# The state of a selective scan in PSUM in place of SBUF, and scan ticks interleaved with ranking pieces

### What is the reference?

```python
def reference(x, txt, ...):
    h = _L0_tok_ref(x, W)                      # patches, rfft, linear: 1,024 tokens of width 64 per batch entry
    h = jnp.concatenate([h, txt], axis=1)      # 4 x 1,152 x 64
    h = h + _L0_attn_ref(_layernorm(h), ...)   # the selective scan
    h = h + _L0_ffn_ref(_layernorm(h), ...)    # product-key memory and attention
    return h

# the scan (d = n = 64), over 1,152 positions
lam = jnp.exp(jnp.einsum('bld,nd->blnd', jax.nn.sigmoid(u @ W_lam.T + b_lam), -8.0 * jax.nn.softplus(A)))
bu = jnp.einsum('bln,bld->blnd', b, u) * jnp.sqrt(1.0 - lam ** 2 + 1e-06)
_, h = jax.lax.associative_scan(combine, (lam, bu), axis=1)     # h_t = lam_t * h_(t-1) + bu_t
y = jnp.einsum('bln,blnd->bld', c, h)
return jax.nn.gelu(skip, approximate=False) * y @ W_out.T

# the memory: 8 heads, the 16 best of 64 keys on each of two sides, the 16 best of their pairs
scores, idx = jax.lax.top_k(sim, 16)
final_scores, pk_idx = jax.lax.top_k(score, 16)
final_scores = jax.nn.softmax(final_scores, axis=-1)
k = jnp.einsum('bnhk,bnhkd->bnhd', final_scores, keys_table[ind])
v = jnp.einsum('bnhk,bnhkd->bnhd', final_scores, values_table[ind])
# then causal attention of every head over these k and v, and the product with Wo
```

### What does the change do?

The arrays for the unit's state (`v_r`, `hs_r`) go. Units 0 to 127 build, scale and scan their state in place in one of two PSUM banks, the third bank of `wide` and `acc`; units from 128 on use the third bank of `wide` alone. The lag between the steps of a unit falls: in the early units build and scale are in one tick, scan and read in the next; in the later ones all four are in one tick. The rings for `b` and `c` are filled together, and `b_ring` moves into the arena. As the PSUM banks have other users, TensorE waits for the scan of the next batch entry before it scores the last tile of one, the scan of an entry from the third on waits for that tile, and the dense heads wait for the first 128 units. On VectorE, scan ticks and ranking pieces become generators that yield after each operation or group that is waited for, and `in_turn` takes from each by turns; the wait for a ranking result stands behind the yield. In a period the first dense tick now comes first, and `gap(i)` (which holds the halving at L1325 and the attention's small steps) comes behind the ranking pieces rather than ahead of them. The other ranking helpers change only from `after(...)` to `yield from after(...)`.

```diff
@@ -36,8 +36,9 @@
 CHUNKS = 3
 CH = LEN // CHUNKS
 UNITS = CHUNKS * PAIRS
-LAG = 5
+LAG = 3
 CY_SLOTS = 3
+EARLY_UNITS = 4 * PAIRS
 HEADS = 8
 KEYS = 64
 TOP = 16
@@ -340,6 +341,8 @@
         acc = ps("acc", [P, 512])
         bc_d = nc.dram_tensor("bc_rows", [2, 4, COPIES, PAIRS, CH], F32).ap()
         wide_flat = wide[:].rearrange("p a b -> p (a b)")
+        state_late = wide[:, 2, 0:CH]
+        state_early = (state_late, acc[:, 0:CH])
 
 
         ident = sb("ident", [P, P])
@@ -384,14 +387,14 @@
         xn_t, gate = xn_gate[0:DIM, :], xn_gate[DIM:P, :]
         carry = sb("carry", [P, PAIRS])
 
-        arena = sb("arena", [P, 13 * CH])
+        arena = sb("arena", [P, 12 * CH])
         x2 = arena[:, 0:64 * VARS].rearrange("p (t v) -> p t v", v=VARS)
 
         def ring(first, n):
             return [arena[:, (first + i) * CH:(first + i + 1) * CH] for i in range(n)]
 
-        lam_r, v_r, z_r, hs_r, cy_r = ring(0, 3), ring(3, 3), ring(6, 2), ring(8, 2), ring(10, CY_SLOTS)
-        b_ring = sb("b_ring", [P, 2, 2, CH])
+        lam_r, z_r, cy_r = ring(0, 3), ring(3, 2), ring(5, CY_SLOTS)
+        b_ring = arena[:, 8 * CH:].rearrange("p (a b c) -> p a b c", a=2, b=2)
         c_ring = sb("c_ring", [P, 2, 2, CH])
 
...
 
-            kept, b_next, c_next, part_next = [0], [0], [0], [0]
+            kept, next_pair, part_next = [0], [0], [0]
             pairs = ALL_CHUNKS * PAIRS // 2
 
             def scan_tick(j):
 
-                while b_next[0] < pairs and SCAN_AT[2 * b_next[0]] <= j + 2 and 2 * b_next[0] // PAIRS < kept[0]:
-                    pair = b_next[0]
+                while next_pair[0] < pairs and SCAN_AT[2 * next_pair[0]] <= j + 2 and 2 * next_pair[0] // PAIRS < kept[0]:
+                    pair = next_pair[0]
                     sync.wait_ge(bc_stored, 4 * 16 * (2 * pair // PAIRS + 1))
                     ring_free(sync, bu_ready, 2 * pair - 2)
                     spread_rows(b_ring, b_in, 0, pair)
-                    b_next[0] += 1
-                while c_next[0] < pairs and SCAN_AT[2 * c_next[0]] + 1 <= j:
-                    pair = c_next[0]
                     ring_free(sync, cy_ready, 2 * pair - 2)
                     spread_rows(c_ring, c_in, 1, pair)
-                    c_next[0] += 1
+                    next_pair[0] += 1
 
             def dense_tick(x):
...
@@ -1036,41 +1036,75 @@
                     dve.wait_ge(convolved, TAPS * n + TAPS)
                     plain(dve)
 
+            def state_of(u):
+
+                return state_early[u % 2] if u < EARLY_UNITS else state_late
+
+            def state_in(u):
+
+                n, slots = u // PAIRS, 2 if u < EARLY_UNITS else 1
+                b = u // UNITS
+                if u % UNITS == 0 and b > 1:
+                    dve.wait_ge(wide_use.drained, wide_use.after(("turned", TILES * (b - 1) - 1, HEADS - 1)))
+                dve.wait_ge(b_in[u // 2 % 2], 16 * (u // 4 + 1))
+                ring_free(dve, cy_ready, u - slots + 1)
+                nc.vector.tensor_tensor(state_of(u), b_ring[:, u // 2 % 2, u % 2, :], u_t[:, n % 2, :],
+                                        ALU.mult).then_inc(bu_ready, 1)
+
+            def state_scaled(u):
+
+                dve.wait_ge(bu_ready, u + 1)
+                dve.wait_ge(z_ready, u + 1)
+                nc.vector.tensor_tensor(state_of(u), z_r[u % 2], state_of(u), ALU.mult).then_inc(scaled, 1)
+
+            def state_scan(u):
+
+                n, p = divmod(u, PAIRS)
+                dve.wait_ge(scaled, u + 1)
+                dve.wait_ge(lam_ready, u + 1)
+                start = 0.0
+                if n % CHUNKS:
+                    start = carry[:, p:p + 1]
+                    dve.wait_ge(carried, u - PAIRS + 1)
+                nc.vector.tensor_tensor_scan(state_of(u), lam_r[u % 3], state_of(u), start,
+                                             ALU.mult, ALU.add).then_inc(scanned, 1)
+
+            def state_out(u):
+
+                p = u % PAIRS
+                dve.wait_ge(scanned, u + 1)
+                nc.vector.tensor_copy(carry[:, p:p + 1], state_of(u)[:, CH - 1:CH]).then_inc(carried, 1)
+                dve.wait_ge(c_in[u // 2 % 2], 16 * (u // 4 + 1))
+                ring_free(dve, y_summed, u - CY_SLOTS + 1)
+                nc.vector.tensor_tensor(cy_r[u % CY_SLOTS], state_of(u), c_ring[:, u // 2 % 2, u % 2, :], ALU.mult
+                                        ).then_inc(cy_ready, 1)
+
             def scan_tick(j):
 
-                u = unit_at(j, 1)
-                if u is not None:
-                    n = u // PAIRS
-                    dve.wait_ge(b_in[u // 2 % 2], 16 * (u // 4 + 1))
-                    ring_free(dve, scanned, u - 2)
-                    nc.vector.tensor_tensor(v_r[u % 3], b_ring[:, u // 2 % 2, u % 2, :], u_t[:, n % 2, :],
-                                            ALU.mult).then_inc(bu_ready, 1)
-                u = unit_at(j, 4)
-                if u is not None:
-                    p = u % PAIRS
-                    dve.wait_ge(scanned, u + 1)
-                    nc.vector.tensor_copy(carry[:, p:p + 1], hs_r[u % 2][:, CH - 1:CH]).then_inc(carried, 1)
-                    dve.wait_ge(c_in[u // 2 % 2], 16 * (u // 4 + 1))
-                    ring_free(dve, y_summed, u - CY_SLOTS + 1)
-                    nc.vector.tensor_tensor(cy_r[u % CY_SLOTS], hs_r[u % 2], c_ring[:, u // 2 % 2, u % 2, :], ALU.mult
-                                            ).then_inc(cy_ready, 1)
-                u = unit_at(j, 2)
-                if u is not None:
-                    dve.wait_ge(bu_ready, u + 1)
-                    dve.wait_ge(z_ready, u + 1)
-                    nc.vector.tensor_tensor(v_r[u % 3], z_r[u % 2], v_r[u % 3], ALU.mult).then_inc(scaled, 1)
-                u = unit_at(j, 3)
-                if u is not None:
-                    n, p = divmod(u, PAIRS)
-                    dve.wait_ge(scaled, u + 1)
-                    dve.wait_ge(lam_ready, u + 1)
-                    start = 0.0
-                    if n % CHUNKS:
-                        start = carry[:, p:p + 1]
-                        dve.wait_ge(carried, u - PAIRS + 1)
-                    ring_free(dve, cy_ready, u - 1)
-                    nc.vector.tensor_tensor_scan(hs_r[u % 2], lam_r[u % 3], v_r[u % 3], start,
-                                                 ALU.mult, ALU.add).then_inc(scanned, 1)
+                new, old = unit_at(j, 1), unit_at(j, 2)
+                new_early = new is not None and new < EARLY_UNITS
+                old_early = old is not None and old < EARLY_UNITS
+                if new_early:
+                    state_in(new)
+                    yield
+                if old_early:
+                    state_scan(old)
+                    yield
+                if new_early:
+                    state_scaled(new)
+                    yield
+                if old_early:
+                    state_out(old)
+                    yield
+                if new is not None and not new_early:
+                    state_in(new)
+                    yield
+                    state_scaled(new)
+                    yield
+                    state_scan(new)
+                    yield
+                    state_out(new)
+                    yield
 
             def dense_tick(x):
...
@@ -1094,9 +1128,10 @@
             def scan_ticks(items):
                 for what, a in items:
                     if what == "s":
-                        scan_tick(a)
+                        yield from scan_tick(a)
                     else:
                         gate_rows(a)
+                    yield
 
             def out_of_scan(n, part):
 
@@ -1117,8 +1152,10 @@
             def after(ins):
 
                 ranked[0] += 1
+                mine = ranked[0]
                 ins.then_inc(rank_step, 1)
-                dve.wait_ge(rank_step, ranked[0])
+                yield
+                dve.wait_ge(rank_step, mine)
                 plain(dve)
 
             groups = range(2 * HEADS)
...
             def find_a(g, k):
                 if dense_tile(g) and k == 0:
                     by_side = [P, 2, len(DENSE_HEADS), KEYS]
-                    after(nc.vector.tensor_tensor(
+                    yield from after(nc.vector.tensor_tensor(
                         apart[:].rearrange("p d s k -> p s d k"),
                         sims[:].rearrange("p (s h) k -> p s h k", s=2)[:, :, dense_two, :],
                         top_v[:].rearrange("p (s h) j -> p s h j", s=2)[:, :, dense_two, 0:1].broadcast_to(by_side),
...
+                yield from after(pairs(cand[:], top_v[:, 0:HEADS, :], top_v[:, HEADS:, :]))
 
             def pair_rows(g, k):
-                after(pairs(cand_i, top_i[:, 0:HEADS, :], idx1[:]))
-                after(nc.vector.tensor_copy(
+                yield from after(pairs(cand_i, top_i[:, 0:HEADS, :], idx1[:]))
+                yield from after(nc.vector.tensor_copy(
```

(52 more changed lines are left out.)

3 lines of the change are left out of this document (2 added, 1 removed).

### What does the profiler show before the change?

One profiled execution on the slowest core, in us unless ns is written; L12 is line 12 of the kernel. 1 busy time (PEld: TensorE's weight loads), 2 busy tenths in 40 slices (PEclk: granted clock), 3 DMA queues, 4 the chain that ended last, 5 costly groups with the idle time before them and its releaser, 6 DMA issues.

```text
span 5378.4 us, 65538 instructions
## 1 busy us (share of the span) xinstructions
PE 3517.8 (65%) x15800; PEld 2195.5 (41%) x15800; DVE 3580.8 (67%) x12857; ACT 2956.7 (55%) x7782; POOL 3849.6 (72%) x3654
## 2 busy tenths in 40 slices
PE   4234455557768857677778857677778746567656
PEld 2122233334445434444445534344445534344445
DVE  5687768887887687767777687767877755412211
ACT  4357545665564465575574565575575534434443
POOL 0377777777766677777777677777777777777774
PEclk6555565568868868868878868868878968878766
DMA  5244334342332343242242343242242212212111
GB/s 124 69 118 126 97 93 113 101 117 76 94 92 77 97 116 89 85 125 73 86 115 77 95 119 90 85 120 80 82 118 68 65 55 67 62 57 67 58 52 30
DMA packets 219534, 474.57 MB, mean 88 GB/s; under 512 B 76996, under 2 KB 89988, under 8 KB 218116
## 3 DMA queue, kind: packets, MB, share of 16 engines
q0 software_dynamic: 116736, 239.31, 15.8%
q1 hardware_dynamic: 102422, 231.08, 15.8%
HBM read 450.06 MB, written 20.05 MB: 87 GB/s over the span
## 4 chain that ended last, share of the span: by engine, by line
DVE 30%; POOL 23%; PE 17%; issue 15%; ACT 13%; DMA 2%; DVEq 1%; SPq 1%; POOLq 0%; ACTq 0%
POOL rows L692 23%; ACT rows L843 7%; DVE arena L1072 4%; PE small L1594 4%; DVE arena L1061 2%; DVE arena L1055 2%; PE acc L1492 2%; DVE hot_f L1243 2%; PE s_bank L1504 2%; DVE e_ring L1082 2%; PE wide L1562 2%; DVE rows L1325 1%; PE wide L1429 1%; PE wide L1571 1%; DVE arena L1046 1%
## 5 line engine op out<-in xcount | busy, mean ns | idle before, releaser
L692 POOL DMA_INDIRECT rows<-in_tables,row_i x3648 | 3849.2, 1055 | 1470.4 <-issue 1468.3
L843 ACT ACTIVATE rows<-rows,weight 128x128 f32<-128x128 f32 x3648 | 1088.5, 389 | 307.3 <-DMA rows<-in_tables,row_i 307.0
L1504 PE MATMUL s_bank<-turned_parts,select 128*128 128x384 bf16 x1920 | 487.8, 369 | 303.9 <-ACT e_ring L787 302.9
L1594 PE MATMUL small<-rows,ident 128*128 128x128 f32 x3648 | 645.6, 351 | 45.7 <-DVE rows L1325 45.2
L1594 PEld LDWEIGHTS small<-rows,ident 128*128 128x128 f32 x3648 | 629.8, 267 | 74.5 <-issue 73.3
L1492 PE MATMUL acc<-e_ring,t_ring 128*128 128x384 f32 x1280 | 614.0, 565 | 9.7 <-issue 8.5
L1325 DVE TENSOR_TENSOR rows<-rows 128x1024 f32<-128x1024 f32 x228 | 277.8, 1218 | 488.8 <-ACT rows L843 488.5
L1571 PE MATMUL wide<-ident,prob 128*128 128x128 f32 x1440 | 280.9, 340 | 487.3 <-ACT prob L829 486.7
L1562 PE MATMUL wide<-k_t,q_t 64*128 64x512 f32 (+3 forms) x960 | 465.3, 604 | 105.1 <-issue 99.7
L1082 DVE SCALAR_TENSOR_TENSOR e_ring<-m_bank,e_ring 128x384 f32<-128x384 f32 x640 | 351.5, 549 | 229.5 <-PE m_bank L1515 97.1
L1515 PE MATMUL m_bank<-turned_parts,select 128*128 128x384 bf16 x640 | 233.2, 364 | 398.4 <-DVE e_ring L1082 397.1
(11 more groups left out here) (180 smaller groups left out, 5517.6 us busy)
## 6 DMA issues: line engine op xcount, KB each, us to landing
b_ring<-bc_rows SPq DMA_DIRECT2D x192, 384.0 KB
c_ring<-bc_rows SPq DMA_DIRECT2D x192, 384.0 KB
rows<-in_tables,row_i POOLq DMA_INDIRECT x3648
t_ring<-in_dense_tables SPq DMA_DIRECT2D x160, 256.0 KB
bc_rows<-bc_f SPq DMA_DIRECT2D x48, 384.0 KB
arena<-in_x SPq DMA_DIRECT2D x11, 1024.0 KB, 11.7
arena<-in_x SPq DMA_DIRECT2D x3, 896.0 KB
out<-out_s SPq DMA_DIRECT2D x36, 32.0 KB
```

The lines of the kernel that those rows point to most:

```text
L692: nc.gpsimd.indirect_dma_start(rows[:, i % SLOTS, j, :], None, tables, bass.IndirectOffsetOnAxis(ap=row_i[:, g % AHEAD, at:at + 1], axis=0 ...
L843: last = nc.scalar.mul(rows[:, at, j, :], rows[:, at, j, :], weight[:, g % AHEAD, h, j:j + 1])
L1504: mm = nc.tensor.matmul(s_bank[:, 0:CH], select[:, c, :], turned_parts[:, n % 2, d, i, :], start=(i == 0), stop=(i == 2))
L1594: mm = nc.tensor.matmul(small[:, 0:ROW], ident[:], rows[:, slot(g, h), j, :], start=(j == 0), stop=(j == FOLDED - 1))
```

### How fast was the old version?

| | |
|---|---|
| median of 3 runs | 5380.38 us (5379.39 to 5384.63) |
| profiled execution | 5380.23 us, span 5378.4 us |
| GpSimd busy | 3849.6 us (72%) |
| VectorE busy | 3580.8 us (67%) |
| TensorE matmuls busy | 3517.8 us (65%) |
| ScalarE busy | 2956.7 us (55%) |
| mean granted TensorE clock | 0.749 of full speed |
| chain that ended last | VectorE 30%, GpSimd 23%, TensorE 17%, issue 15%, ScalarE 13% |

### Did it help?

The edit saved 2.5% of the run time.

The changed kernel took 5248.49 us (median of 4 runs, 5245.9 to 5252.48) against 5381.1 us before: a ratio of 0.9753, 95% interval 0.9736 to 0.977, or 133 us less. The forecast was 5,268 us.

What follows compares the result with a forecast made beforehand. The prediction took GpSimd's gathers to bound the kernel: of 166 us that scans cost them about 142 us goes, and 80% of that, 114 us, arrives, for 5,268 us, range 5,205 to 5,350.

Steps and rivals of the forecast that it cites:

- GpSimd, which issues the gathers, holds the kernel: Whole kernel: 3,648 gathers at 1.055 us plus about 0.30 us between two make 4,943 of the 5,378 us.
- A VectorE operation with two SBUF inputs holds a gather that begins under it: Gathers under VectorE operations: two SBUF inputs cause the excess over 0.94 us, about 405 us; a PSUM operand avoids it.
- About 142 us of gather time goes: Gathers during scans: with scaling, scan and read given a PSUM operand, about 0.86 of 166 us goes.
- the forecast had 166: Gathers before 4,100 us: scans cost 0.061 us on each of 2,715, 166 us in all.
- the square of an operation's length: Unit's four long VectorE operations: a gather's wait grows with length squared, so 0.22 of 1.53 stays, from the first multiplication.
- 80% of the gather time saved arrives: Whole kernel: GpSimd's slack is small, but VectorE's dependent steps and the score path take over in places, leaving 114 us.
- the score path: Scoring, which with VectorE's dependent steps takes over in places, so that only 80% of the gather gain arrives.
- The alternation only hides VectorE's waits for itself, and GpSimd profits little from that: Scan ticks interleaved with ranking pieces: little profit expected for GpSimd; no separate size given.
- its way to a slower kernel: Later units' dependent steps in one tick and bank: 0.2 us each adds 154 us, ending near 5,420; slower 0.09.

### Why the prediction came out right, and where its sum was wrong

**The outcome and its cause.** The kernel went from 5381.1 to 5248.49 us, ratio 0.9753. Two parts of the change made this together, and each is worth its full price only beside the other: the unit's state in PSUM, by which VectorE's scaling, scan and read no longer hold GpSimd's gathers, and the alternation of scan ticks with ranking pieces, by which VectorE doesn't wait for its own results and the gathers' slots come free sooner. With the state back in SBUF and everything else as changed it took 5347.64 us (99 us slower); with scan ticks and ranking pieces whole in place of alternating, and the state in PSUM, 5344.03 us (96 us slower); with both put back, and the old order of the parts of a period, 5386.05 us. The measured time is inside the forecast's range of 5,205 to 5,350 us around 5,268, but the forecast put all of the gain down to the place of the state. (Its own terms, 114 us off 5,380, give 5,266.)

**GpSimd, which issues the gathers, holds the kernel: right, but not alone.** With only the scan's second input moved to SBUF, the gathers took 69 us more and the kernel 56 us. With ticks and pieces whole, the gathers took 32 us less than in the changed kernel and the kernel 96 us more, as GpSimd waited for slots that VectorE, ScalarE and TensorE were late to empty. That gathers and idle time add up to the span shows where the time went; it holds for any engine:

```
                                     time us   gathers us   mean ns   "issue" before them us   VectorE busy us
before                               5381.1    3849.2       1055      1468.3                   3580.8
changed                              5248.49   3746.3       1027      1436.8                   3575.5
state in SBUF, alternating           5347.64   3872.4       1062      1417.7                   3576.9
scan alone reads two SBUF tiles      5304.82   3815.2       1046      1429.6                   3579.1
whole, state in PSUM, new order      5344.03   3714.0       1018      1566.0                   3653.9
whole, state in PSUM, old order      5360.67   3691.3       1012      1609.6                   3652.8
whole, state in SBUF, old order      5386.05   3781.5       1037      1542.8                   3654.9
```

**A VectorE operation with two SBUF inputs holds a gather that begins under it: right.** In the changed kernel the gathers that began under scaling, scan or read lost nothing (0 us above their bare 0.944 us in all); with the state in SBUF, and all else the same, they lost 18, 72 and 49 us. The read writes to SBUF with one operand in PSUM, and held none. With the scan's second input alone moved to SBUF, and its result still in PSUM, gathers under scans lost 64.8 us and the kernel took 56 us more. That is the cleanest proof, as the order of VectorE's operations stayed. The Trainium skill, page "Advanced Engine Details and Errata", section "Miscellaneous Facts", says that GpSimd shares a read and a write interface with VectorE and conflicts with its instructions "in a 2-port perf mode or with two SBUF inputs". By that rule, the trace agrees: a gather beginning at 2413.79 under a scan of two SBUF tiles took 1.59 us, one at 2589.18 under a scan with one operand in PSUM 0.95.

**About 142 us of gather time goes: the mechanism was right, the net was 103 us.** The gathers that began under the unit's four operations lost 152 us before (the forecast had 166) and 17 us after, 135 us less and near the forecast. The forecast shared the loss out by the square of an operation's length, which gives scaling, scan and read 86% and the scan alone 57%; they had 83% (126 of 152 us) and the scan 41% (62.8).

Chunk preparation (layer norm and convolution of a chunk) gave back 37 us more, and the trace shows why that too is largely the unit's. From the kernel before:

```profile
1171.70 0.55 DVE L989 TENSOR_TENSOR sq<-xc 64x384 f32<-64x384 f32 x1
1171.89 3.52 POOL L692 DMA_INDIRECT rows<-in_tables,row_i  x1 [0.30 <-issue]
1172.17 0.54 DVE L1046 TENSOR_TENSOR arena<-b_ring,u_t 128x384 f32<-128x384 f32 x1
...
1173.64 1.00 DVE L1072 TENSOR_TENSOR_SCAN arena<-arena,carry 128x384 f32<-128x384 f32 x1
```

This gather began under a squaring with one SBUF tile for both inputs, was held through the multiplication, read, scaling and scan behind it as well, and ended at 1175.41, some 0.76 us after the end of the scan. In the kernel before, 28 gathers took more than 2.3 us and lost 60 us together; 14 of them, with 36 us, began in chunk preparation (with it, the adding of the scan's output), and all 14 ended 0.75 to 0.76 us after the end of a unit's scan. Three of these began in the last moments of an operation that reads PSUM, so the operation at a gather's start doesn't tell all. In the changed kernel there are 5 such gathers, with 9 us, none of them in chunk preparation. Why some gathers are held through several operations and others, as the one at 2617.56 before, get through at the end of the first, is not known.

But the other operations with two SBUF inputs, which the change doesn't touch, hold more: the one-hot steps of the ranking (its operations on `hot_f`) 144.1 us in place of 99.4, the halving of rows 127.0 in place of 103.3. The sum had taken them as fixed, and this is the term that failed. With the state in PSUM and ticks and pieces whole, the one-hot steps hold 106 us in the old order of a period and 127 in the new one, and alternation makes that 144. The last step can be read from the timeline. When the two first one-hot steps run back to back, a gather held by the first ends, and the next one begins late in the second step, 0.98 us into its 1.41 on average, and loses 0.28 us. With an operation of a scan unit between the two (33 of the 76 gathers of the changed kernel that begin under the second step), it begins 0.59 us into the step and loses 0.64 (the gather at 2571.47 took 1.48 us). What the new order adds, and that the halving holds more, was not tried by itself.

**80% of the gather time saved arrives: right beside the alternation, and wrong without it.** With the state put back in SBUF the gathers took 126 us more and the kernel 99 (0.79 of it); with the scan's second input alone, 69 and 56 (0.81). With ticks and pieces whole and in the old order, the place of the state takes 90 us off the gathers and 25 us off the time (0.28), as GpSimd's waits for a free slot grow by 67. Whether the score path takes its part of what doesn't arrive, as the forecast said, was not tried.

**"The alternation only hides VectorE's waits for itself, and GpSimd profits little from that": this step failed.** The alternation is worth 96 us. The forecast had such a price as its way to a slower kernel (0.2 us for each of the later units' three dependent steps, 154 us), but didn't see that alternation is what takes it away. Its size was too high: at the 0.13 us a step measured here, 768 steps would cost some 100 us, an estimate. Against the kernel before this is no saving of VectorE's, which was busy 3580.8 us there: the lag of five ticks had kept a unit's steps apart, the change puts them next to each other, and alternation makes up for it. Whole, a dependent step starts 0.04 us after the end of the one before; alternating, the next operation starts 0.08 us before it. VectorE's busy time is 3653.9 us whole and 3575.5 alternating. And the profit does reach GpSimd, over the slots, which come free when ScalarE has weighed the fetched rows, VectorE halved and TensorE summed them. On average over the 228 heads, the weighing ended 17.4 us after the last gather alternating and 22.4 whole, and the halving began 1.6 us behind it in place of 2.1; GpSimd's time before gathers is 1436.8 us in place of 1566.0. So most of it comes through ScalarE, whose weighing comes sooner; that this is because VectorE gives it its inputs sooner is argued from its order of work, and wasn't tried. On the price of such a step the Trainium skill differs: the page "VectorE: DVE Perf Modes", section "The DRAIN you can't avoid", reports of eight copies in a row that a semaphore after each "costs nothing extra". Here a step that waits for the one right before it started 0.12 to 0.13 us later, in the stretches shown, than one that doesn't, and the measurement decides.

**Why the total came out near all the same.** With ticks and pieces whole and in the old order, all the rest of the change, the place of the state among it, brought only 17 us against the kernel before (5377.73 to 5360.67). The missed 96 us of the alternation and 17 us of the period's order fill what the place alone didn't bring. That the forecast of 114 us came near the measured 133 is thus partly luck: two errors that cancel.

### What carries over to other kernels?

Where GpSimd issues the gathers that bound a kernel, look at which VectorE operations run when a gather begins: those with two SBUF inputs hold it until their end, at times through the ones behind them, and one operand in PSUM was enough to stop that for the three operations here, wherever the result went. Then follow what frees the gathers' slots, for cheaper gathers turn into waits if the engine behind them is late. On an engine that works through chains of dependent operations, interleaving two independent chains shortens its work (here VectorE was busy 78 us less and the kernel took 96 us less than with the chains whole). A lag between steps that is given up, as here, brings such chains in, so the two measures should be priced together.

### What did the runs show that I had not expected?

- A held gather doesn't pay its whole time afresh: in the stretches shown each one ended 0.74 to 0.83 us after the end, in the trace, of the last operation that held it, less than its bare time of 0.94.
- The gains of place and of alternation don't add. From 5386.05 us, the place alone brings 25 us (5360.67) and the alternation with the new order alone 38 us (5347.64), but both together 138 us (5248.49).
- Alternating makes the untouched one-hot steps more harmful to the gathers (126.9 us whole, 144.1 alternating, with the same order of a period). The new order alone had done as much (106 us in the old one).
- The rings' joint filling, the waits on shared PSUM banks and the lag of 3 in place of 5 together moved the time by 8 us only (5377.73 to 5386.05, with the rest put back), since 68 us less in the gathers met 75 us more of waiting.
